# Relative targets stored in tile order, and the transposed one-hot built from them

### What does this kernel compute?

```python
# layer one
msg = concat([x[src], edge_attr]) @ W_msg.T + b_msg
h = segment_sum(msg, dst) / max(deg, 1)
x = layernorm(x + relu(concat([x, h]) @ W_app.T + b_app))
# layer two
h = relu(concat([x[src], x[dst]]) @ W1 + b1)
w = sigmoid(h @ W2 + b2)
agg = segment_sum(w * x[src], dst)
x = layernorm(x + layernorm(x + agg) * gamma + beta)
```

### What does the change do?

The prologue writes `rel_nat` with tile order within a row (element `j*128 + p` holds edge `8 p + j`), reading `dst_f` in edge order. The comparison in layer two then reads `rel_bc` and writes `ST` in the order in which both lie. The DMAs and the values in `ST` are the same.

```diff
-                nc.vector.tensor_scalar(rel_nat[:, :], dst_f[:, :], base[:, 0:1], None, ALU.subtract).then_inc(dve_pro, 1)
+                nc.vector.tensor_scalar(rel_nat[:, :].rearrange("g (j p) -> g p j", j=TILES),
+                                        dst_f[:, :].rearrange("g (p j) -> g p j", j=TILES),
+                                        base[:, 0:1], None, ALU.subtract).then_inc(dve_pro, 1)
...
-                    nc.vector.tensor_scalar(ST[:, u, :, :].rearrange("w j p -> w p j"),
-                                            rel_bc[:, u, :].rearrange("w (p j) -> w p j", j=TILES),
+                    nc.vector.tensor_scalar(ST[:, u, :, :].rearrange("w j p -> w (j p)"), rel_bc[:, u, :],
                                             iota_p[:, 0:1], None, ALU.is_equal).then_inc(st_ready, 1)
```

### Where does the old version spend its time?

One profiled execution on the slowest core, in us unless ns is written; L12 is line 12 of the kernel. 1 busy time (PEld: TensorE's weight loads), 2 busy tenths in 40 slices (PEclk: granted clock), 3 DMA queues, 4 the chain that ended last, 5 costly groups with the idle time before them and its releaser, 6 DMA issues.

```text
span 2362.9 us, 38679 instructions
## 1 busy us (share of the span) xinstructions
PE 1595.6 (68%) x10412; PEld 1417.3 (60%) x10412; DVE 1550.6 (66%) x5926; ACT 119.4 (5%) x320; POOL 1780.2 (75%) x1672
## 2 busy tenths in 40 slices
PE   4777877776787778674666666666666666666664
PEld 3666666665566667563565656565655656665654
DVE  6566575666656665645577776777677767777776
ACT  2000000000000000000000000000000000000000
POOL 7777777777777777773777787778777777777773
PEclk9777698778877877876787777777777777777786
DMA  4334343434444333423444444444444444444441
GB/s 120 118 117 125 107 132 109 125 116 123 118 118 122 118 115 115 125 87 90 119 130 125 121 120 128 124 126 124 126 126 122 125 124 125 121 124 125 122 123 49
DMA packets 190044, 279.26 MB, mean 118 GB/s; under 512 B 78062, under 2 KB 123269, under 8 KB 190006
## 3 DMA queue, kind: packets, MB, share of 16 engines
q0 software_dynamic: 66560, 163.68, 24.4%
q1 hardware_dynamic: 103752, 100.66, 14.5%
q10 hardware_dynamic: 19693, 14.48, 2.3%
HBM read 263.98 MB, written 14.69 MB: 118 GB/s over the span
## 4 chain that ended last, share of the span: by engine, by line
POOL 53%; issue 19%; PE 16%; DMA 8%; DVE 1%; POOLq 0%; ACT 0%; DVEq 0%
POOL ring L204 27%; POOL ring L798 26%; PE ps L891 6%; DMA ring<-table,src_slot 5%; PE ps_agg L688 4%; PE ps L893 3%; DMA ring<-in_x_dram,src_slot 3%; PE ps_agg L904 1%; PE ps L467 0%; PE ps L469 0%; DVE S L856 0%; POOLq L314 0%; PE ps L468 0%; DMA q_parts<-q_blk 0%; DVE stats L322 0%
## 5 line engine op out<-in xcount | busy, mean ns | idle before, releaser
L798 POOL DMA_INDIRECT ring<-table,src_slot x832 | 979.0, 1177 | 286.8 <-issue 251.2
L204 POOL DMA_INDIRECT ring<-in_x_dram,src_slot x832 | 800.3, 962 | 259.3 <-issue 253.2
L891 PE MATMUL ps<-ring,ident 128*128 128x128 f32 x1664 | 524.7, 410 | 419.5 <-DMA ring<-table,src_slot 419.5
L688 PE MATMUL ps_agg<-S,ring 128*128 128x128 f32 x3328 | 526.6, 328 | 241.0 <-DMA ring<-in_x_dram,src_slot 234.3
L688 PEld LDWEIGHTS ps_agg<-S,ring 128*128 128x128 f32 x3328 | 495.5, 238 | 279.0 <-DMA ring<-in_x_dram,src_slot 253.4
L891 PEld LDWEIGHTS ps<-ring,ident 128*128 128x128 f32 x1664 | 378.6, 280 | 437.2 <-issue 394.0
L893 PE MATMUL ps<-q_win,ST 128*128 128x128 bf16 x2496 | 370.0, 274 | 0.0
L569 DVE SCALAR_TENSOR_TENSOR act_out<-ps,bcast 128x128 f32<-128x128 f32 x832 | 198.9, 298 | 229.1 <-PE ps L893 228.6
L893 PEld LDWEIGHTS ps<-q_win,ST 128*128 128x128 bf16 x2496 | 288.2, 130 | 35.3
L827 DVE TENSOR_SCALAR ST<-rel_bc,iota_p 128x1024 bf16<-128x1024 bf16 x104 | 260.6, 2509 | 0.1
L856 DVE TENSOR_SCALAR S<-iota_w,rel,weight 128x128 f32<-128x128 f32 x832 | 224.0, 357 | 5.6 <-ACT weight L575 3.8
(11 more groups left out here) (112 smaller groups left out, 1038.7 us busy)
## 6 DMA issues: line engine op xcount, KB each, us to landing
ring<-in_edge_attr_dram SPq DMA_DIRECT2D x103, 512.0 KB, 3.4
rel_bc<-rel_rows SPq DMA_DIRECT2D x104, 256.0 KB, 3.4
ring<-in_x_dram,src_slot POOLq DMA_INDIRECT x832
ring<-table,src_slot POOLq DMA_INDIRECT x832
q_win<-q_parts SPq DMA_DIRECT2D x104, 96.0 KB, 2.1
table<-tab_blk ACTq DMA_DIRECT2D x26, 242.0 KB
q_parts<-q_blk ACTq DMA_DIRECT2D x26, 181.5 KB
src_slot<-in_src_dram SPq DMA_DIRECT2D x206, 4.0 KB, 1.5
```

The lines of the kernel that those rows point to most:

```text
L204: nc.gpsimd.indirect_dma_start(out=ring[:, u, j * D:(j + 1) * D], out_offset=None, in_=x, in_offset=bass.IndirectOffsetOnAxis(ap=src_slot[ ...
L688: last = nc.tensor.matmul(ps_agg[u % 2][:, at:at + W], ring[:, u, lhs_at + j * D:lhs_at + (j + 1) * D], S[:, u, j, :], start=j == 0, stop= ...
L798: nc.gpsimd.indirect_dma_start(out=ring[:, u, 2 * j * D:2 * (j + 1) * D], out_offset=None, in_=table, in_offset=bass.IndirectOffsetOnAxis( ...
L891: nc.tensor.matmul(cols, ident[:, :], ring[:, u, (2 * j + 1) * D:(2 * j + 2) * D], start=True, stop=False)
```

### How long did it take before?

| what | value |
|---|---|
| median of 3 executions | 2357.73 us (2357.71 to 2360.64) |
| span of the profiled execution | 2362.9 us |
| TensorE matmuls busy | 1595.6 us, 68% |
| VectorE busy | 1550.6 us, 66% |
| GpSimd busy | 1780.2 us, 75% |
| gathers of layer one, L204 | 832, mean 962 ns |
| gathers of layer two, L798 | 832, mean 1177 ns |
| `ST`, L827 | 104, mean 2509 ns, 260.6 us in all |
| chain that ended last | GpSimd 53%, issue 19%, TensorE 16%, DMA 8%, VectorE 1% |

### Faster or slower?

The kernel now needs 7.4% less time.

| what | before | after |
|---|---|---|
| median | 2358.57 us (2357.71 to 2360.64, 4 runs) | 2184.39 us (2179.44 to 2186.85, 4 runs) |
| ratio to before | | 0.9264, 95% interval 0.9248 to 0.9279 |
| span of the profiled execution | 2362.9 us | 2184.9 us |
| first gather of layer two starts | 1094.8 us | 1094.4 us |
| last gather of layer two starts | 2326.1 us | 2149.2 us |

The spans differ by 178.0 us and the medians by 174.2: the profiled execution of the kernel before was a few us slower than its timed ones. Layer one ends within 0.4 us of where it did, what follows the last gather has lost about 1 us (36.8 to 35.7), and the stretch between the first and the last gather of layer two has gone from 1231.3 to 1054.7 us, 176.6 less. The busy time of those same 832 gathers fell by 176.6 us, and GpSimd's idle time ahead of them stayed (286.8 us before, 286.9 after).

The account below looks back on a forecast made before the run. The prediction took GpSimd's gathers, held up by the one-hot, to bound layer two. 2357.7 us less 177 for the gathers plus 2 for the prologue gave about 2183, and lost TensorE overlap made it 2188; range 2168 to 2235 us.

Parts of the forecast that it names:

- The rule: Layer two: the 2.5 us one-hot on VectorE holds up GpSimd's gathers while it runs, 1.9 us a group.
- The gain of 1.7 us a group: Layer two: hold-up of 1.9 us a group less 0.2 left after the change; over 104 groups 177 us.
- The new one-hot: Layer two, VectorE: with both sides contiguous bf16, expected to take 0.35 to 0.75 us in place of 2.5.
- TensorE would not become the limit: Layer two: TensorE's idle time falls from 3.9 to about 2.2 us a group, so it still fits at the same clock.
- the 5 us set aside for that: Allowance for some lost overlap in TensorE, raising the forecast from about 2183 to 2188 us.
- the 2 us added for it to the end: Prologue, VectorE: the subtraction's strided write may take 2.5 us in place of 0.75, adding up to 2 us once.
- The strongest case for a slower kernel: Layer two: gathers are held up by their own transfers, not the one-hot; about 2365 us; chance of slower 0.02.
- The milder miss: Layer two: new one-hot at one element a cycle and over 1 us of hold-up, near 2250 us; no chance given.

### Why was the prediction right, and where its terms were off?

The forecast was 2188 us, in a range of 2168 to 2235 us, and 2184.4 us were measured. The main cause is shown: the old one-hot, written with a stride, held one gather a group up, and GpSimd, which sets the pace of layer two, paid for it. Layer two's 832 gathers went from 979.0 to 802.4 us busy, 176.6 of the 178.0 us between the spans. Two added VectorE operations of the same length tell that it is the operation on VectorE that holds a gather up, and not its length alone: with a contiguous f32 scaling of 1.84 us a group the changed kernel took 2326.9 us and its mean gather 1139 ns, with a reduction of 1.81 us in the same place 2178.2 us and 958 ns (1700 to 2100 us). The two differ in their amounts as well, as the scaling reads and writes 3200 elements and the reduction reads 1600 and writes one. A reduction that writes 1024 elements with the old stride in 4.70 us left the mean gather at 958 ns too.

- The rule (GpSimd is held up while the one-hot runs) was right in the main. In 67 of 93 groups between 1200 and 2300 us the old one-hot started between 0.05 us before and 0.59 us after the start of a gather, and that gather ended 0.11 to 0.13 us after the one-hot. By the Trainium skill, page "SBUF — State Buffer", section "Who interferes with whom", VectorE and GpSimd share a pair of ports; a VectorE operation in a two-port mode takes it whole, and a reduction never does. By the same page's section "A bandwidth-pool intuition that's wrong (but worth ruling out)" a DMA from GpSimd is blocked until about 115 ns after the end of the VectorE operation. The trace agrees: 0.12 us in these groups, and no hold-up by reductions. That a two-port mode is what the old one-hot ran in is not shown here. "While it runs" was too wide: an operation that starts 0.63 us or later in a gather leaves that gather at about 0.95 us, and if it is still running when the next one starts, the next one waits. The 0.12 us is not the only distance, either: old gathers that began 0.18 us or more behind the one-hot ended about 0.3 us after it, and beside the new one-hot of 0.48 us at 1735 us the gather ended 0.81 us after it.
- The gain of 1.7 us a group was right, with two small misses that offset each other: the hold-up was put at 1.9 us a group before and 0.2 us after, and measured 1.84 and 0.12 us. Over the whole layer the gathers lost 176.6 us in 104 groups, 1.70 us each.
- The new one-hot was expected at 0.35 to 0.75 us and took 0.48.
- That TensorE would not become the limit was right, but its idle time was mis-sized: 2.6 us a group against the 2.2 of the forecast. The forecast left the clock where it was; the granted clock from 1200 to 2150 us went from 0.79 to 0.84 and, from 1700 to 2100 us, the mean `ps` product with the ring from 414 to 383 ns. Nor was overlap lost: GpSimd's idle time ahead of the gathers of layer two is 286.9 us against 286.8, so the 5 us set aside for that were not needed.
- The prologue's subtraction, which now stores with the stride, took 2.50 us as forecast, but the 2 us added for it to the end was too much: the prologue's last conversion came 1.0 us later once the later start is taken off (1.29 less 0.29), layer one's first gather behind the prologue started at 34.66 us in place of 34.23, and layer two's first at 1094.4 in place of 1094.8. Nothing of it is left by then. So neither this term nor the one before was needed. Without the two the sum is 2180.7 us, 3.7 us too low, since the gain was put at 177 us and the medians differ by 174.2; with them it is 3.6 us too high.
- The strongest case for a slower kernel, that the gathers are long by their own transfers and merely coincide with the one-hot, falls with the pair of added operations: the transfers of those two kernels are the same, and their times differ by 149 us.
- The milder miss, a slower new one-hot with over 1 us of hold-up and about 2250 us, did not come, but something near it did with a part of the change. The old one-hot read its row contiguously and stored with a stride of 256 bytes. With the layout of the targets left as it was and the operation walked in the order of its store, so that the store is contiguous and the read has a step of 8 elements, the one-hot took 1.14 us, the hold-up was 0.62 us a group and the kernel took 2237.5 us, 53 us over the full change.

VectorE's own length is not the cause at this size: the short reduction gave VectorE 1.81 us a group back and the time did not rise. When VectorE has much more to do, its length does become a cause: with the reduction of 4.70 us a group added, which leaves the gathers at 958 ns, VectorE was busy for 378 of 400 us (1700 to 2100 us) and the kernel took 2326.5 us.

### What carries over to other kernels?

When GpSimd issues the transfers that set the pace, look in the timeline for gathers that are longer than their neighbours and end shortly after a VectorE operation, by nearly the same distance each time; that operation's length then costs time even where VectorE is not the limit (here it was busy for 66% of the span). Shorten it by making both sides contiguous, the store first, or give the work to a form that leaves the gathers alone. How fast an operation gets through its elements is no guide to whether it holds gathers up: the old one-hot, 1024 elements in 2.50 us, did, and a reduction over 1600 elements in 1.81 us did not. Move the strided access to where it happens once.

### What did the runs show of the hardware?

- A strided store is dear. With bf16 results 256 bytes apart, 1024 elements took 4.70 us in a reduction and 4.72 us in a comparison of two tensors, and 2.50 us in the comparison and the subtraction with one tensor input, close to half. It looks as if these moved two elements at a time; that reading is argued from the ratio and the hold-up, not shown. By the Trainium skill, page "VectorE: DVE Perf Modes", section "What auto-detection actually checks", the engine takes the two-port mode 2×_2P if a single source and the destination lie in SBUF with outermost dimensions that are both even or equal, and a step of ±1 is the condition of 2×_1P, for 16-bit tensors. That fits.
- A bf16 read with a step of 16 bytes and a contiguous store took 1.14 us against 0.48 us with both contiguous.
- A comparison of two SBUF tensors holds back gathers that begin beside it, until 0.3 us after its end, and lets one finish that began 0.04 us or more before it; with it the mean gather of 1300 to 2300 us was 1360 ns. The Trainium skill, page "SBUF — State Buffer", section "Who interferes with whom", states that a VectorE operation with two SBUF inputs contends with a GpSimd instruction that reads SBUF and not with one that only writes it. The trace fits that, if a gather reads at its start and writes later; what the gather does at these moments is inferred. The same section tells of a probe in which `tensor_tensor`, the form used here, did not stall a DMA; the gathers here were held back by it, and the measurement decides.
- The changed kernel with the reduction added was slightly the quickest, 2178.2 us against 2184.4, measured on different occasions; its mean gather of 1300 to 2100 us is 957 ns against 964. It may be that the one-hot met gathers at better moments. That was not tested.
